# 66 extra matmuls with unread results between the last steps of a loop iteration

**Profile.** How to read it: one execution, slowest core, us unless ns; L and a number is a source line. 1 busy time by engine, 2 the same in 40 slices (tenths; PEclk the granted TensorE clock), 3 DMA queues, 4 the chain that set the end, 5 groups by cost and what they waited for, 6 DMA issues and landing times. The chain is left out here.

```text
span 4035.7 us, 117481 instructions
## 1 busy us (share of the span) xinstructions
PE 3636.1 (90%) x45824; PEld 2678.0 (66%) x45824; DVE 3277.6 (81%) x7238; ACT 2313.0 (57%) x5089; POOL 1323.1 (33%) x1898
## 2 busy tenths in 40 slices
PE   4789999999999999999999999999999999999986
PEld 3456776666676666677666677666667666667654
DVE  3688888888888888888888888888888888888863
ACT  0346565655566555666555656565666655566653
POOL 2433333323334333334333333333333433333210
PEclk9989999999999999999999999999999999999987
DMA  2233233433333333334333324343333333333432
GB/s 70 75 92 103 75 109 95 111 99 104 82 96 103 107 98 102 90 94 111 95 101 107 98 76 111 95 108 102 105 83 98 108 100 97 101 90 94 110 84 46
DMA packets 229109, 385.96 MB, mean 96 GB/s; under 512 B 120310, under 2 KB 129384, under 8 KB 228444
## 3 DMA queue, kind: packets, MB, share of 16 engines
q1 hardware_dynamic: 228700, 379.48, 35.3%
HBM read 301.58 MB, written 77.53 MB: 94 GB/s over the span
## 5 line engine op out<-in xcount | busy, mean ns | idle before, releaser
L1857 ACT ACTIVATE prob<-unit 128x400 f32<-128x400 f32 x3072 | 1408.2, 503 | 873.3 <-PE unit L1547 729.2
L2049 DVE TENSOR_REDUCE mx<-rowmax 128x1 f32<-128x481 f32 (+3 forms) x2496 | 1556.8, 649 | 241.6 <-PE rowmax L1516 231.8
L1547 PE MATMUL unit<-q_stack,k_stack 128*128 128x200 bf16 x6144 | 914.3, 259 | 112.1 <-PEq L2378 86.5
L1516 PE MATMUL rowmax<-khi,q_rows 128*128 128x481 bf16 (+3 forms) x2496 | 870.1, 387 | 30.7 <-DVE mx L2049 24.6
L1547 PEld LDWEIGHTS unit<-q_stack,k_stack 128*128 128x128 bf16 x6144 | 547.2, 102 | 426.1 <-issue 181.7
L1558 PE MATMUL pv_acc<-prob,v_aug 128*9 128x100 f32 x24576 | 679.2, 255 | 3.5 <-ACT prob L1857 2.2
L1558 PEld LDWEIGHTS pv_acc<-prob,v_aug 128*9 128x9 f32 x24576 | 512.0, 93 | 191.8 <-issue 106.1
L1516 PEld LDWEIGHTS rowmax<-khi,q_rows 128*128 128x128 bf16 (+1 forms) x2496 | 250.7, 105 | 196.6 <-issue 113.9
L2299 POOL TENSOR_TENSOR kf<-kf,khi 128x481 f32<-128x481 f32 (+1 forms) x192 | 212.1, 1104 | 404.5 <-ACT kf L1825 400.2
L2285 POOL TENSOR_TENSOR stat_cross<-stat_cross,minus_half 100x1 f32<-100x1 f32 x96 | 53.3, 555 | 711.2 <-DVE stat_cross L1985 711.2
L2303 POOL TENSOR_TENSOR klo<-kf,kmid 128x481 bf16<-128x481 f32 (+1 forms) x192 | 217.8, 1134 | 15.4
(11 more groups left out here) (190 smaller groups left out, 6170.9 us busy)
## 6 DMA issues: line engine op xcount, KB each, us to landing
k_stack<-k_parts SPq DMA_DIRECT2D x1536, 90.2 KB, 3.2
ctxT<-in_ctxT SPq DMA_DIRECT2D x160, 722.0 KB, 5.9
k_parts<-khi SPq DMA_DIRECT2D x64, 361.0 KB, 3.3
k_parts<-kmid SPq DMA_DIRECT2D x64, 361.0 KB, 3.6
k_parts<-klo SPq DMA_DIRECT2D x64, 361.0 KB, 4.0
ctxN<-in_ctx_main SPq DMA_DIRECT2D x32, 704.0 KB
q_stack<-q_parts SPq DMA_DIRECT2D x768, 12.5 KB
q_stack<-mrow SPq DMA_DIRECT2D x128, 0.8 KB
```

The costliest lines, as they stand in the source:

```text
L1516: mm(rowmax[0:w, n % 2, 0:cw], flat[:, t * P:t * P + w], kpart[L, "hi"][:, at:at + cw], start=True, stop=True).then_inc(sem(f"max{L}_score ...
L1547: last = mm(unit[:, u % 2, i * 2 * T:(i + 1) * 2 * T], k_stack[:, p, at:at + P], qs[:, 2 * p * T:2 * (p + 1) * T], start=True, stop=True)
L1857: nc.scalar.activation(prob[u % PROBS][:], unit[:, u % 2, 0:GROUP * T], ACT.Exp, scale=scale).then_inc(sem(f"prob{L}"), 1)
L2049: v.tensor_reduce(mx[L][0:w, t, s:s + 1], rowmax[0:w, n % 2, 0:K_CUTS[s][1]], AX.X, ALU.max).then_inc(sem(f"max{L}_read"), 1)
```

**Timings so far.**

| what | value |
|---|---|
| time, median of 3 runs | 4037.94 us (4036.57 to 4041.01) |
| the profiled execution's own time | 4040.51 us |
| its span | 4035.7 us |
| PE busy (TensorE matmuls) | 3636.1 us, 90% |
| DVE busy (VectorE) | 3277.6 us, 81% |
| ACT busy (ScalarE) | 2313.0 us, 57% |
| POOL busy (GpSimd) | 1323.1 us, 33% |
| mean granted clock of TensorE, 1 being full | 0.939 |

**Task.**

```python
def attention(x, ctx, Wq, Wkv, Wo, bo):           # second context attention, in the layer L2
    q = x @ Wq
    k, v = jnp.split(ctx @ Wkv, 2, axis=-1)
    out = lowmem_attention(heads_to_batch(q), heads_to_batch(k), heads_to_batch(v))
    return batch_to_heads(out) @ Wo + bo
...
def sdpa(q, k, v):
    scores = jnp.einsum('bid,bjd->bij', q, k) * SCALE
    probs = jax.nn.softmax(scores, axis=2)
    return jnp.einsum('bij,bjd->bid', probs, v)
```

**Patch.** A helper `keep_warm(n)` issues n matmuls of 128 columns in bf16 that overwrite the first bank of `rowmax`; nothing reads what they write. Before them TensorE waits until VectorE has read all of `maxima1`. The helper acts in the loop body alone, and is called four times: 10 after `q2`, 30 after `pv2T`, 8 after `o2T`, 18 after `out2`.

```diff
+                    def keep_warm(n):
+
+                        if kind == "loop":
+                            pe.wait_ge(*nth("max1_read", MSTEPS))
+                            rows_ = q_rows[1][:].rearrange("p h t -> p (h t)")[:, 0:P]
+                            for _ in range(n):
+                                mm(rowmax[:, 0, 0:P], rows_, kpart[1, "hi"][:, 0:P], start=True, stop=True)
...
                         yield 95
                         project("q2", wq2[:], hT["cross1"][:], D, T, *nth("h2T_out", 1))
+                        keep_warm(10)
...
                         yield from cross(2, 66)
                         yield SHARED_TICKS["pv2T"][0]
                         pv_rows(2)
+                        keep_warm(30)
                         yield SHARED_TICKS["o2T"][0]
                         transpose("o2T", on["cross2"][:], D, T, *nth("pv2T_out", 1))
+                        keep_warm(8)
                         yield SHARED_TICKS["out2"][0]
                         project("out2", oT["cross2"][:], wo2[:], T, D, *nth("o2T_out", 1))
+                        keep_warm(18)
```

**Estimate beforehand.** TensorE was taken to bound most of an iteration, with the change acting in the tail: 0.5 us gained there plus 1.3 after the barrier, less 0.2, is 1.6 an iteration, 45 in 28: 3993 us, range 3963 to 4028.

**Effect.** Change in run time: +0.46%.

The changed kernel takes 4056.93 us (median of 20 runs, 4039.21 to 4078.04) against 4038.11 us before (20 runs, 4033.14 to 4042.43). The ratio is 1.0046, 95% interval 1.0032 to 1.0059: slower by 0.46%, where 1.1% faster was forecast. The spread has grown from 9 to 39 us. The profiled execution took 4062.77 us.

What follows compares the result with a forecast made beforehand.

Steps and rivals of the forecast that it cites:

- The change takes no work away and adds 66 matmuls of at most 76 ns: Loop tail: groups of 10, 30, 8 and 18 last at most 0.8, 2.3, 0.6 and 1.4 us, mostly inside TensorE's gaps.
- The transpose and the projection on the closing chain gain 0.5 us: Loop tail: at 2.4 GHz the transpose falls from 0.40 to about 0.25 us, the projection from 0.72 to 0.40.
- The barrier moves by 0 to 0.3 us: Loop end: the last 18 matmuls end at about VectorE's last addition, making the barrier later; counted as 0.2 us lost.
- The TensorE work after the barrier gains 1.3 us: Start of next iteration: 4.7 us of TensorE work shrink by up to 2.2 us, 1.3 counted as VectorE is busy too.
- The rival named beside the forecast: Tail: clock falls as before, last 18 matmuls at half speed delay the barrier 1.2 us an iteration, 4072 us; slower: 0.10.

Runs made afterwards that it cites:

- the kernel with 26 late starts of 27: The kernel before, loop untouched, with 36 matmuls of 8 columns (72 TensorE instructions) added once in the last filling iteration: 4116.21 us, ratio 1.0192.

**Why the prediction was wrong.**

**The main cause.** The change was forecast to make the kernel 45 us faster and made it 18.8 us slower, because its 66 matmuls are 132 more instructions in a loop body of 2947. TensorE gets its instructions in blocks of 16 KB, and with the longer body one more block is fetched right at the loop's end (410 instruction packets in the run where there were 382). The way back to the top of the loop waits for that fetch: TensorE's branch took 774 ns in the median and up to 3434, where it had taken 357 and at most 397, and its first work came 2.27 us after the barrier's semaphore clear in the mean, in place of 1.45, and up to 4.69. Over 27 iterations that is 22 us. With the changed loop left as it is and 132 more instructions run once ahead of it, which moves the block boundaries, every start was back at 1.45 us and the kernel took 4036.5 us, 20.4 less. With the kernel before, its loop untouched and 72 instructions run once ahead of it, the starts came 4.02 us after the clear and the time rose to 4116.2 us. The loss is the fetch's, and not the work's: 18 matmuls of 482 columns, the same columns in 36 instructions, gave 4029.7 us.

**The sum as it came out.** Forecast were 0.5 us gained in the tail, 0.2 lost at the barrier and 1.3 gained behind it, 1.6 us gained an iteration. Measured were 0.41 gained in the tail, 0.29 lost at the barrier, 0.82 lost to the late start, and 0.22 lost in the work behind it: an iteration of 120.75 us where it had been 119.84.

**A late start costs more than its lateness.** In the changed kernel 18 of 27 iterations started late. They also took longer from TensorE's first work to the four transposes `pv2T`: 112.70 us in the mean against 111.66 in the other nine, with the clock low for 5.1 us of the first 20 against 3.0. That the low clock is what made them longer isn't shown, since no run holds it fixed.

**"The change takes no work away and adds 66 matmuls of at most 76 ns": this is the step that failed.** Its sizes were right: the matmuls ran in 1.84, 0.61 and 1.17 us for 30, 8 and 18, and fitted the gaps as forecast. But it costed the added instructions by their busy time alone and put their fetch at nothing, where the late starts it brought cost 0.82 us an iteration. The profile of the kernel before had the evidence that instructions are fetched all along: a queue with 382 instruction packets, 12 in each loop iteration. I had read it as background.

**"The transpose and the projection on the closing chain gain 0.5 us": right in the main.** From the four transposes to VectorE's last addition the tail shrank from 5.76 to 5.35 us, 0.41 us; the two matmul groups took 0.28 and 0.43 us where they had taken 0.40 and 0.72.

**"The barrier moves by 0 to 0.3 us": right, at the upper end.** From the last addition to the clear it is 0.78 us where it was 0.49, with the last 18 matmuls ending after VectorE (in the iteration looked at, 2071.22 us against 2070.94).

**"The TensorE work after the barrier gains 1.3 us": mis-sized, and the largest error that remains without the fetch.** From TensorE's first work to the four transposes `pv2T` the changed kernel took 112.35 us where it had been 112.13, and 111.86 with 18 matmuls of 482 columns in place of the 66. The clock did stay at 2.4 GHz through most or all of the barrier, but then it fell all the same: of the first 20 us after the clear it was low for 5.8 us before the change, for 4.7 with it, and for 3.3 with the 18 wide matmuls (after TensorE's start alone 4.4, 4.4 and 3.3). In the changed loop with shifted blocks, seven of 28 iterations escaped this fall while the clock dipped near their end, and took 111.7 us from TensorE's start to the four transposes; eleven that had each of the two once took 112.3. So a low stretch of 3.4 us at the top of the loop is worth 0.6 us when all of it is taken away. That it is so little because VectorE is busy there too is likely, but no run shows it.

**What was not in the sum at all: the clock dips a second time, near the end of the body.** In that stretch 32 matmuls of 8 columns last 2.9 us, and behind them the clock is often low. The kernel before, two iterations in its timeline:

```profile
2036.84 2.91 PE L1712 MATMUL bank_c<-vs,probT 100*100 100x8 f32 x32
...
2040.56 1.56 PE L1558 MATMUL pv_acc<-prob,v_aug 128*9 128x100 f32 x64
...
2159.90 2.47 PE L1558 MATMUL pv_acc<-prob,v_aug 128*9 128x100 f32 x64
```

The same place in the changed kernel:

```profile
2050.49 2.91 PE L1720 MATMUL bank_c<-vs,probT 100*100 100x8 f32 x32
...
2054.21 2.72 PE L1558 MATMUL pv_acc<-prob,v_aug 128*9 128x100 f32 x64
```

64 matmuls take 1.56 us in one iteration and 2.47 in the next, on the same kernel. Before, an iteration with one such dip took 112.49 us to the four transposes and one without 110.89, 1.6 us less; three with a dip of double length took 114.08. 19 of 28 iterations had a dip before, 25 with the change, 26 with the wide matmuls, 21 in the changed loop with shifted blocks. Why it became more frequent isn't shown: the shorter low stretch at the top and the dip could hang together, and no run takes them apart. What was left of the forecast 1.3 us is 0.27 us in the mean, with the 18 wide matmuls.

**What the idea was worth.** Without the fetch the sum is 0.41 us in the tail, less 0.27 for the barrier, plus 0.27 in the body: 0.41 us an iteration, 11 us in 27. The variant with 18 wide matmuls was 8.3 us faster than the kernel before (ratio 0.9979, interval 0.9969 to 0.9989), not 45.

**The rival named beside the forecast** had the clock fall in the tail as before, with the last 18 matmuls at half speed (4072 us). The kernel did get slower, but that is luck for the rival and no support for it: the 18 matmuls took 1.17 us at full clock, and the loss came from the instruction fetch.

**What to carry to other kernels.**

Instructions cost more than their busy time in a loop that branches back: look at the packets of the instruction queue, count the instructions between the last fetch and the loop's end, and when an edit changes that count, or changes the code ahead of the loop, expect the back edge to get slower or faster for that reason alone. Where added matmuls are to keep TensorE's clock up, make them few and wide: 18 of 482 columns gave a mean granted clock of 0.962, 66 of 128 columns gave 0.963 (with the blocks shifted) for nearly four times the instructions, and 66 of 8 columns gave 0.938, no more than the kernel before. Before you judge a small edit to such a loop, compare the time from the barrier to each engine's first work in both traces; a late start on one engine alone, with "issue" as its reason, a 16 KB transfer beside it and a branch of microseconds, is the sign.

**What the runs showed of the hardware that I hadn't expected.**

- A loop of 28 iterations can lose 79 us (1.9%) to 72 instructions run once ahead of it. The Trainium skill, "Runtime: NRT & Kernel Launch", section "Instruction fetch mechanics", warns of a stall when a taken branch's target lies outside the blocks at hand, as the target must then be fetched. In these traces the stall isn't there at every back edge: in all 27 iterations of the kernel before, TensorE starts about 1.45 us after the clear, with no 16 KB instruction packet in the 10 us before the clear. It is there wherever a fetch near the loop's end is done later than about 0.1 us after the clear, with up to 5.04 us from the clear to the first work.
- The extra fetch didn't start at a fixed time. In the changed kernel it began between 1.8 us ahead of the clear and 1.7 us after it, with the same instructions each time. The spread of 39 us between its 20 runs fits this: the kernels with no late start in their traces spread over 6 to 9 us. It isn't proved by it, for the kernel with 26 late starts of 27 spread over 7.5 us in its four runs.
- With the 18 wide matmuls the granted clock stayed at 1.00 across the barrier's pause of nearly 2 us, and in 26 of 27 iterations fell only when TensorE was at work again, 1.6 to 2.9 us after the clear. In the changed kernel with its late starts, 11 of 26 falls came while TensorE still waited.
